# Re-ordering a two-branch feed-forward kernel: float tiles first, integer conversion on VectorE, fuse weights in four loads

**Trace summary.** How to read it: one execution, slowest core, us unless ns; L and a number is a source line. 1 busy time by engine, 2 the same in 40 slices (tenths; PEclk the granted TensorE clock), 3 DMA queues, 4 the chain that set the end, 5 groups by cost and what they waited for, 6 DMA issues and landing times.

```text
span 116.0 us, 1939 instructions; the slowest of 8 cores (113.0 to 116.0 us)
## 1 busy us (share of the span) xinstructions
PE 103.7 (89%) x716; PEld 89.9 (78%) x716; DVE 67.7 (58%) x130; ACT 49.2 (42%) x104; POOL 43.8 (38%) x60
## 2 busy tenths in 40 slices
PE   6667799999999999999999999999999980599980
PEld 4447679888888888889999999999999950478980
DVE  0565353768888884367788855768989550000552
ACT  5194163265544455486665763662652440000000
POOL 2014417354665445400000000069999999300000
PEclk9975559999999999999999999999999999679999
DMA  3999999999999999999999899500000000000211
GB/s 88 212 238 302 318 322 335 328 337 339 339 333 313 337 305 295 338 316 320 320 301 292 206 237 341 223 0 0 0 6 0 0 0 0 0 0 0 89 52 45
DMA packets 4905, 22.69 MB, mean 196 GB/s; under 512 B 672, under 2 KB 928, under 8 KB 4768
## 3 DMA queue, kind: packets, MB, share of 16 engines
q1 hardware_dynamic: 4896, 22.56, 61.9%
HBM read 22.04 MB, written 0.52 MB: 195 GB/s over the span
## 4 chain that ended last, share of the span: by engine, by line
PE 51%; DMA 20%; POOL 19%; DVE 2%; SPq 2%; issue 2%; POOLq 1%; ACT 1%; DVEq 0%
PE gate L442 13%; PE up L442 13%; PE acc_a L479 11%; DMA fraw<-in_wfuse 11%; PE acc_b L496 9%; DMA raw<-in_wA 9%; POOL flo L261 7%; POOL fraw L256 7%; POOL fhi L259 4%; PE gate L496 2%; DVE wlo L331 2%; PE gate L534 1%; PE up L534 1%; POOLq L59 1%; SPq L200 1%
## 5 line engine op out<-in xcount | busy, mean ns | idle before, releaser
L241 POOL TENSOR_SCALAR wint<-raw 128x512 f16<-128x512 int32 x28 | 18.0, 660 | 24.7 <-DMA raw<-in_wA 17.8
L331 DVE TENSOR_TENSOR wlo<-raw,whi 128x512 fp32r<-128x512 f32 x30 | 22.5, 805 | 1.6 <-ACT whi L276 1.3
L305 ACT ACTIVATE hhi<-h 128x256 fp32r<-128x256 f32 x24 | 10.0, 417 | 30.1 <-DVE h L392 30.1
L398 DVE TENSOR_TENSOR hlo<-h,hhi 128x256 fp32r<-128x256 f32 x24 | 12.9, 539 | 11.1 <-ACT hhi L305 11.1
L276 ACT ACTIVATE whi<-raw 128x512 fp32r<-128x512 f32 x30 | 16.6, 616 | 0.0
L479 PE MATMUL acc_a<-whi,hhi 128*128 128x512 f32 x28 | 12.0, 429 | 0.0
L256 POOL TENSOR_SCALAR fraw<-fraw 128x512 f32<-128x512 f32 x1 | 0.6, 622 | 28.3 <-DMA fraw<-in_wfuse 28.3
L479 PE MATMUL acc_a<-whi,hlo 128*128 128x512 f32 x28 | 11.0, 392 | 0.0
L261 POOL TENSOR_TENSOR flo<-fraw,fhi 128x512 fp32r<-128x512 f32 x7 | 9.7, 1383 | 0.6
L392 DVE SCALAR_TENSOR_TENSOR h<-up,vecs,sg 128x256 f32<-128x256 f32 x14 | 6.7, 480 | 4.8 <-PE up L442 3.3
L295 ACT ACTIVATE sg<-gate,vecs 128x256 f32<-128x256 f32 x14 | 6.5, 467 | 7.0 <-PE gate L442 4.3
(11 more groups left out here) (112 smaller groups left out, 220.9 us busy)
## 6 DMA issues: line engine op xcount, KB each, us to landing
raw<-in_wA SPq DMA_DIRECT2D x13, 768.0 KB, 12.3
raw<-in_wB SPq DMA_DIRECT2D x10, 768.0 KB, 8.5
fraw<-in_wfuse SPq DMA_DIRECT2D x1, 1792.0 KB, 12.8
xrow<-in_x SPq DMA_DIRECT2D x2, 256.0 KB, 3.4
raw<-in_wA SPq DMA_DIRECT2D x1, 512.0 KB, 6.6
lraw<-in_wlocal SPq DMA_DIRECT2D x1, 512.0 KB, 10.9
raw<-in_wA SPq DMA_DIRECT2D x1, 256.0 KB, 8.1
dsb<-in_dscale SPq DMA_DIRECT2D x1, 256.0 KB, 8.2
```

The lines of the kernel that those rows point to most:

```text
L241: pool.tensor_scalar(wint[:, t % HI, part], ints[:, part], 1.0, 1.0, ALU.mult, ALU.mult).then_inc(s_int, 1)
L305: act.activation(hhi[:, t % HB, :], h32[:, t % 2, :], ACT.Copy).then_inc(s_hhi, 1)
L331: dve.tensor_tensor(wlo[:, b % LO, part], raw[:, t % RAW, part], whi[:, t % HI, part].bitcast(F32), ALU.subtract).then_inc(s_wlo, 1)
L398: dve.tensor_tensor(hlo[:, t % HB, :], h32[:, t % 2, :], hhi[:, t % HB, :].bitcast(F32), ALU.subtract)\
```

**Starting point.**

| | before |
|---|---|
| median time | 117.03 us (116.79 to 117.27, 2 runs) |
| the profiled execution, its own time | 117.83 us |
| its span, slowest core (core 1) | 116.0 us |
| spans of the 8 cores | 113.0 to 116.0 us |
| PE busy | 103.7 us, 89% |
| VectorE busy | 67.7 us, 58% |
| ScalarE busy | 49.2 us, 42% |
| GpSimd busy | 43.8 us, 38% |
| HBM read | 22.04 MB |

**Task.**

```python
def _layernorm(x, axis=-1, eps=1e-05):
    m = jnp.mean(x, axis=axis, keepdims=True)
    v = jnp.var(x, axis=axis, keepdims=True)
    return (x - m) / jnp.sqrt(v + eps)
...
    def _L0_attn_ref(...):  # S = 128, F = 1248, G = 6
        approx_up = hidden_states @ up_w.T
        delta = hidden_states @ gate_w.T - local_point
        neg_factor = jnp.where(delta > 0, 1.0, -1.0)
        log_delta = jnp.log(jnp.abs(delta))
        keep = (jnp.abs(delta) <= 2.5)
        approx_out = approx_up @ local_approx_output.T
        for idx in range(G):
            m = idx + 1
            dterm = jnp.exp(log_delta * m - discount_factor[idx])
            if m % 2 == 1:
                dterm = dterm * neg_factor
            tmp = dterm * approx_up
            if m > 4:
                tmp = tmp * keep
            approx_out = approx_out + tmp @ fuse_weight[:, :, idx].T
        ffn_out = silu(hidden_states @ ffn_gate_w.T) * (hidden_states @ ffn_up_w.T) @ ffn_down_w.T
        return approx_out + ffn_out

    def _L0_ffn_ref(...):                     # FF = 1792, ternary int32 weights with scales
        gate_w, up_w, down_w = gate_t * gate_s[:, None], up_t * up_s[:, None], down_t * down_s[:, None]
        return (silu(x @ gate_w.T) * (x @ up_w.T)) @ down_w.T
    xn = _layernorm(x)                        # x: (2, 1024, 512) float32
    s = _L0_attn_ref(xn, ...)
    g = silu(_L0_ffn_ref(xn, ...))
    return x + s * g
```

**Patch.** The 24 tiles get one order, BBBABAABAABAABABAABAAAAB, with the local products ahead of them; these and the first B tile are written out pass by pass in the order in which operands get ready. GpSimd normalises half of the first 128 rows, splits the weights of the distance product and computes the discount factors, and has nothing to do after that. VectorE converts the gate and up weights of a whole A tile to fp16 in one operation of 1024 columns; ScalarE still converts the down weights. The opening loads the local weights in three parts and the first three tiles in thirds of 256 KB, and splits the turned rows by pairs of column blocks. The discount factors are multiplied into the Taylor terms (as ratios of neighbouring factors), so that the fuse weights are only split: the high part on ScalarE, the low part on VectorE, one piece after every second A tile, from four loads that stand between tile loads. In the last stage the Taylor products come first and the last down product after them. Warm-up products are 23 for 20, and the two that stood ahead of the first real product are gone. The four accumulators become slices of one tensor, which the turned rows use first.

The core of the diff (removed lines, all in the kernel above, are left out; so are helpers that only have other indices):

```diff
+ORDER = "BBBABAABAABAABABAABAAAAB"
+UNITS = len(ORDER)
+NTH = [ORDER[:u].count(ORDER[u]) for u in range(UNITS)]
+UNIT_A = [u for u in range(UNITS) if ORDER[u] == "A"]
+UNIT_B = [u for u in range(UNITS) if ORDER[u] == "B"]
...
+WARM = 23
+SPLIT = 3
...
+TERM_AFTER = {u: n // 2 for n, u in enumerate(UNIT_A) if n % 2 == 0}
+FUSE_AFTER = {u: n // 2 for n, u in enumerate(UNIT_A) if n % 2 == 1}
...
+LOCAL_PARTS = DISTANCE_HALVES + (PROJECTION,)
...
+            for n, part in enumerate(LOCAL_PARTS):
+                sp.dma_start(lraw[:, part], wlocal[:, part]).then_inc(s_local[n], 16)
+            def third(u, p):
+                sp.dma_start(target(u)[:, PARTS[p]], source(u)[:, PARTS[p]]).then_inc(s_part[u][p], 16)
+            third(0, 0)
+            third(0, 1)
...
+            for u in (1, 2):
+                third(u, 0)
+                third(u, 1)
+            third(0, 2)
+            sp.dma_start(target(SPLIT), source(SPLIT)).then_inc(s_raw[SPLIT % RAW], 16)
+            third(1, 2)
+            third(2, 2)
+            for u in range(SPLIT + 1, UNITS):
+                before = u - RAW
...
+                sp.dma_start(target(u), source(u)).then_inc(s_raw[u % RAW], 16)
+                if u in FUSE_AFTER and FUSE_AFTER[u] % 2 == 0:
+                    m = FUSE_AFTER[u]
+                    pieces = slice(m * H, min(m + 2, G + 1) * H)
+                    sp.dma_start(fuse_flat[:, pieces], wfuse[:, pieces]).then_inc(s_fuse[m // 2], 16)
+            sp.dma_start(dsb[:, :], dscale).then_inc(s_ds, 16)
...
+            pool.wait_ge(s_neg, 1)
+            pool.wait_ge(s_rs, 1)
+            pool.tensor_scalar(xn[:, 0, 0:HALF], xrow[:, 0, 0:HALF], negm[:, 0:1], rstd[:, 0:1], ALU.add, ALU.mult)\
+                .then_inc(s_xn_pool, 1)
+            for n, part in enumerate(DISTANCE_HALVES):
+                pool.wait_ge(s_local[n], 16)
+                pool.tensor_scalar(lhi[:, part], lraw[:, part], 1.0, 1.0, ALU.mult, ALU.mult).then_inc(s_dhi, 1)
+            for n, part in enumerate(DISTANCE_HALVES):
+                pool.wait_ge(s_dhi, n + 1)
+                pool.tensor_tensor(llo[:, part], lraw[:, part], lhi[:, part].bitcast(F32), ALU.subtract).then_inc(s_dlo, 1)
...
+            pool.tensor_tensor(minus[:, 1:G], minus[:, 1:G], vecs[:, DISC:DISC + G - 1], ALU.add).then_inc(s_pow, 1)
+            pool.wait_ge(s_pow, 3)
...
+            def fuse_high(m):
+                act.wait_ge(s_fuse[m // 2], 16)
+                act.activation(fhi[:, m, :], fraw[:, m, :], ACT.Copy).then_inc(s_fhi, 1)
...
+            for k in (1, 3):
+                act.wait_ge(s_T, k + 1)
+                act.activation(xhi[:, k, :], turned[:, k, 0:ROWS], ACT.Copy).then_inc(s_xhi_act, 1)
+            act.wait_ge(s_local[2], 16)
+            for part in PROJECTION_HALVES:
+                act.activation(lhi[:, part], lraw[:, part], ACT.Copy).then_inc(s_phi, 1)
+            weights_high(0, 0)
+            weights_high(0, 1)
+            for n in range(2):
+                act.wait_ge(s_xlo, n + 1)
+                act.activation(xhi16[:, both(n), :], turned[:, both(n), 0:ROWS], ACT.Copy, scale=XS).then_inc(s_xhi16, 1)
+            weights_high(1, 0)
+            weights_high(1, 1)
+            for u in range(UNITS):
+                coming = ORDER[u + 2] if u + 2 < UNITS else None
...
+                act.wait_ge(s_gate, u + 2)
+                act.activation(sg[:, u % 2, :], banks(u)[0][:, 0:ROWS], ACT.Silu,
+                               scale=vecs[:, GSC + NTH[u]:GSC + NTH[u] + 1] if ORDER[u] == "A" else 1.0).then_inc(s_silu, 1)
+                if coming == "B":
+                    weights_high(u + 2, 0)
+                act.wait_ge(s_free, u + 2)
+                if u >= HB:
+                    act.wait_ge(s_down, u - HB + 1)
+                act.activation(hhi[:, u % HB, :], h32[:, u % 2, :], ACT.Copy).then_inc(s_hhi, 1)
+                if coming == "A":
+                    integers_down(u + 2)
+                if coming == "B":
+                    weights_high(u + 2, 1)
+                if u < SPLIT:
+                    weights_high(u, 2)
+                if coming == "B" and u + 2 >= SPLIT:
+                    weights_high(u + 2, 2)
+                if u in FUSE_AFTER:
+                    fuse_high(FUSE_AFTER[u])
...
+            def integers(u):
+                a = NTH[u]
+                dve.wait_ge(*landed(u, 1))
...
+                dve.tensor_scalar(wint[:, a % INTS, :], raw[:, u % RAW, 0:2 * CW].bitcast(I32), 1.0, None, ALU.mult)\
+                    .then_inc(s_int, 1)
+            def fuse_low(m):
+                dve.wait_ge(s_fhi, m + 1)
+                dve.tensor_tensor(flo[:, m, :], fraw[:, m, :], fhi[:, m, :].bitcast(F32), ALU.subtract).then_inc(s_flo, 1)
...
+            def term(m):
+                old, new = up[:, (m + 1) % 2, :], up[:, m % 2, :]
+                if m:
...
+                    link(dve.scalar_tensor_tensor(out=new, in0=old, scalar=em[:, m - 1:m], in1=(near if m == 5 else delta)[:, :],
+                                                  op0=ALU.mult, op1=ALU.mult))
+                link(dve.tensor_scalar(thi[:, m, :], new, 1.0, None, ALU.mult))
+                dve.tensor_tensor(tlo[:, m, :], new, thi[:, m, :].bitcast(F32), ALU.subtract).then_inc(s_term, 1)
...
+            for k in (0, 2):
+                dve.wait_ge(s_T, k + 1)
+                dve.tensor_scalar(xhi[:, k, :], turned[:, k, 0:ROWS], 1.0, None, ALU.mult).then_inc(s_xhi_dve, 1)
+            for n in range(2):
+                dve.wait_ge(s_xhi_act, n + 1)
+                dve.wait_ge(s_xhi_dve, n + 1)
+                dve.tensor_tensor(xlo[:, both(n), :], turned[:, both(n), 0:ROWS], xhi[:, both(n), :].bitcast(F32), ALU.subtract)\
+                    .then_inc(s_xlo, 1)
+            projection_low()
+            weights_low(0, 0)
+            weights_low(0, 1)
+            local_out()
+            weights_low(1, 0)
+            weights_low(1, 1)
+            dve.wait_ge(s_vec, 16)
+            for scales in (slice(GSC, GSC + JA), slice(USC, USC + JA)):
+                dve.tensor_scalar(vecs[:, scales], vecs[:, scales], 1.0 / XS, None, ALU.mult).then_inc(s_scales, 1)
...
+            for u in range(UNITS):
+                coming = ORDER[u + 2] if u + 2 < UNITS else None
+                dve.wait_ge(s_up, u + 2)
+                dve.wait_ge(s_silu, u + 1)
+                dve.scalar_tensor_tensor(out=h32[:, u % 2, :], in0=banks(u)[1][:, 0:ROWS],
+                                         scalar=vecs[:, USC + NTH[u]:USC + NTH[u] + 1] if ORDER[u] == "A" else 1.0,
+                                         in1=sg[:, u % 2, :], op0=ALU.mult, op1=ALU.mult).then_inc(s_free, 1)
+                if u == 0:
+                    for n in range(2):
+                        dve.wait_ge(s_xhi16, n + 1)
+                        dve.scalar_tensor_tensor(out=xlo16[:, both(n), :], in0=turned[:, both(n), 0:ROWS], scalar=XS,
+                                                 in1=xhi16[:, both(n), :], op0=ALU.mult, op1=ALU.subtract).then_inc(s_xlo16, 1)
+                if coming == "A":
+                    integers(u + 2)
+                if coming == "B":
+                    weights_low(u + 2, 0)
+                dve.wait_ge(s_hhi, u + 1)
+                dve.tensor_tensor(hlo[:, u % HB, :], h32[:, u % 2, :], hhi[:, u % HB, :].bitcast(F32), ALU.subtract)\
...
+                if coming == "B":
+                    weights_low(u + 2, 1)
+                if u < SPLIT:
+                    weights_low(u, 2)
+                if coming == "B" and u + 2 >= SPLIT:
+                    weights_low(u + 2, 2)
+                if u == SPLIT:
+                    nearby()
+                if u in TERM_AFTER:
+                    term(TERM_AFTER[u])
+                if u in FUSE_AFTER:
+                    fuse_low(FUSE_AFTER[u])
...
+            def local_and_first():
+                distance, projection = banks(-1)
+                gate, up_bank = banks(0)
+                for k in range(KT):
+                    pe.wait_ge(s_dhi, k // 2 + 1)
+                    pe.wait_ge(s_xhi_act if k % 2 else s_xhi_dve, k // 2 + 1)
+                    some(distance, lhi[:, DISTANCE], xhi, k, first=(k == 0))
+                pe.wait_ge(s_dlo, 1)
+                for k in (0, 1):
+                    some(distance, llo[:, DISTANCE], xhi, k)
+                pe.wait_ge(s_xlo, 1)
+                for k in (0, 1):
+                    some(distance, lhi[:, DISTANCE], xlo, k)
+                pe.wait_ge(s_dlo, 2)
+                for k in (2, 3):
+                    some(distance, llo[:, DISTANCE], xhi, k)
+                for k in range(KT):
+                    pe.wait_ge(s_phi, k // 2 + 1)
+                    some(projection, lhi[:, PROJECTION], xhi, k, first=(k == 0))
+                pe.wait_ge(s_xlo, 2)
+                some(distance, lhi[:, DISTANCE], xlo, 2)
+                some(distance, lhi[:, DISTANCE], xlo, 3, final=True).then_inc(s_gate, 1)
```

(166 more changed lines are left out.)

333 lines of the change are left out of this document (122 added, 211 removed).

**Outcome.** Run time went down by 8.6%.

| | before | after |
|---|---|---|
| median time | 116.94 us | 106.9 us by the ratio |
| ratio | 1 | 0.9145 (0.9106 to 0.9183) |
| profiled execution, its own time | 117.83 us | 108.05 us |
| span, slowest core | 116.0 us (core 1) | 106.2 us (core 7) |
| PE, VectorE, ScalarE, GpSimd busy | 103.7, 67.7, 49.2, 43.8 us | 100.9, 72.2, 53.7, 6.1 us |

On a second chip the same kernel took 107.02 us against 117.57, ratio 0.9116 (0.9058 to 0.9175). In some executions of either kernel two or more cores are granted less clock and the time is longer, so the ratios are those of executions without that.

The account below looks back on a forecast made before the run. TensorE was taken as the bound, busy for all of 31.6 us in mid run. Gains of 5.9 us at the end and 2.0 at the opening, less 0.5 of waits, made 7.4: 117.0 - 7.4 = 109.6 us, range 107 to 113.

Parts of the forecast that it names:

- its wait of 4.5 us: Before the last stage, 93 to 100 us: TensorE waits 4.5 us for GpSimd's fuse-weight chain, which the change removes.
- what bounds the opening: 9 to 17.4 us: half clock loses 3.6 us, late operands 1.2; float tiles first and 256 KB pieces gain 2 us.
- the clock behind the wait: Last stage: 13.0 us at clock 0.88 against 11.6 for 96 products at full clock; 1.4 us lost.
- the price on VectorE: Running tiles: integer conversion of 1024 columns moved to VectorE costs at most 1.4 us a tile; waits may add 0.5 us.
- The other side of the forecast: 24 tiles: VectorE's sum passes TensorE's by a fifth, 97 us rather than 81, ending near 125; slower overall given 0.03.

**Why the prediction was right in direction and too small.**

**The main cause of the measured 10 us** is one chain: a single 1792 KB load of the fuse weights behind all tile loads (13 us), and GpSimd's 21 operations on them (21 to 24 us), which together set when the last stage may begin, near 99 us on the slowest core. With this part alone put back into the new kernel the time was that of the old one (ratio 1.003, where the new kernel had 0.912 on that chip). The forecast named this chain and its wait of 4.5 us, and both were right: the wait is 0 in the trace after.

The forecast added up 4.5 us for this wait, 1.4 for the clock behind it and 2.0 for the opening, less 0.5 for waits on VectorE: 7.4 us. On the slowest cores, in the same order, 4.5, 1.6, 3.3 and 0 were measured, 9.4 of 9.8 us of span.

**Step that failed: what bounds the opening.** The forecast took 3.6 us as lost to half clock between 9 and 17.4 us on the slowest core, and 2.0 us of that as gained. Four of the old kernel's cores ran their opening at full clock and show what the clock was worth. Core 2 (busy us of TensorE, its weight loads, VectorE, ScalarE, GpSimd; then granted clock, DMA share, GB/s), and two groups of four products on it:

```profile
9.00:13.00 4.00, 3.94 (x35) 3.36 (x33) 2.63 (x6) 2.08 (x4) 1.19 (x3) 1.00 1.04 318
...
10.60 0.63 PE L518 MATMUL up<-xhi,wint 128*128 128x128 f16 x4
11.03 0.63 PE L518 MATMUL gate<-xlo,wint 128*128 128x128 f16 x4
...
13.40 0.61 PE L442 MATMUL gate<-xhi,wint 128*128 128x256 f16 x4 [0.46 <-POOL wint L241]
13.84 0.60 PE L442 MATMUL gate<-xlo,wint 128*128 128x256 f16 x4
```

The same on core 1, the slowest, at a clock of 0.50:

```profile
10.79 0.63 PE L518 MATMUL up<-xhi,wint 128*128 128x128 f16 x4
11.22 0.63 PE L518 MATMUL gate<-xlo,wint 128*128 128x128 f16 x4
...
13.84 1.04 PE L442 MATMUL gate<-xhi,wint 128*128 128x256 f16 x4 [0.70 <-POOL wint L241]
14.66 1.06 PE L442 MATMUL gate<-xlo,wint 128*128 128x256 f16 x4
```

The old kernel does its first tile in products of 128 columns. Four of them follow each other every 0.43 us at either clock, and four of 256 columns take no longer at full clock (0.44 us). So until 13 us half clock cost nothing, and TensorE only looks busy: its 32 products give what 16 of 256 columns give in 1.8 us. Both cores then waited for the second tile's conversion, behind a load of 768 KB that landed at 12.7 us on core 2 and at 13.2 on core 1. Only from there on did half clock cost core 1 time: the next 20 products took it 4.1 us and core 2 2.2 us, 1.9 us lost and not 3.6. The new kernel did not win that back: its slowest core began at half clock too (0.59 between 9 and 13 us) and ended the running stage 2.0 us behind core 0, which was granted full clock.

What the opening did gain shows between cores at full clock. Core 2 of the old kernel ended its running stage at 92.9 us, and core 0 of the new one at 89.9: 3.0 us, on the slowest cores 3.3. By 13.4 us the new kernel's core had done the local products and four sixths of a float tile's gate and up products, 4.7 us of work, and the old one's 1.8. The opening's gain is thus operands that come in time and are used in full width: the first real products start at 7.4 to 8.9 us by core (9.2 to 9.9 before), on local weights of 0.5 MB, and float tiles follow that give TensorE 4.2 us of work for 768 KB where an integer tile gives 2.7. Loading the first tiles whole cost cores at full clock about 1.5 us, and one float tile in place of three about 2, both over different chips and so only rough.

**Step that was mis-sized: the clock behind the wait.** It was put at 1.4 us, as 13.0 us less 96 products of 256 columns at 0.12 us. Half of that work runs as 24 products of 512 columns, which follow each other every 0.227 us and not 0.24. Without the wait the stage takes 11.35 us at a clock of 1.00, in the new kernel and in the old one with only its load moved, so the clock cost 1.6 us on that core, and 1.5 to 2.9 us on 15 of 16 cores that waited 2.8 to 5.1 us.

**Step that missed: the price on VectorE.** An integer conversion of 1024 columns was put at up to 1.4 us by a subtraction of 512 columns, and 0.5 us of waits were charged. It takes 0.683 us, as long as that subtraction of 512 (0.687), and TensorE waits for VectorE nowhere in the running stage. The Trainium skill, "VectorE: DVE Perf Modes", section "Mode 2×_2P", says that an operation with one tensor and a constant may use both read ports for it and give two fp32 results a cycle, which one on two tensors can't; the trace agrees, with twice the columns in the same time.

**What the forecast did not see: how the parts hang together.** It added the end and the opening as if each could be had alone. With the fuse weights loaded last and split on GpSimd as before, the new opening gives nothing: the late load stands behind tile loads that fill the DMA engines and was issued at 65.1 us (63.2 in the old kernel), so TensorE only comes earlier to a wait of up to 6.7 us instead of 4.5. And with only the load moved ahead, in the old kernel, 4.2 us are saved and not the 6.1 of the wait and its clock: GpSimd then works beside VectorE through the float tiles, the subtractions take 1233 ns, and TensorE waits up to 2.4 us for them. The Trainium skill, "SBUF — State Buffer", section "Who interferes with whom", says that a VectorE instruction with both inputs in SBUF contends with a GpSimd instruction that reads SBUF; here 687 ns alone, 1233 ns beside it. So of the whole 4.2 us come from the load's place, and about 5.8 from the opening (3.0 to 3.3), from splitting the weights on ScalarE and VectorE in pieces between the tiles, and from the mixed order of the tiles. How the rest of about 2.5 us falls on the last two was not measured apart.

**The integer conversion on VectorE gains nothing by itself.** With it put back on GpSimd the new kernel took 107.4 us against 107.0. The other side of the forecast, VectorE as the bound at 125 us, did not come: VectorE is busy 23.7 of 31.6 us in mid run. A wait of that kind did appear in the old kernel with its load moved, where GpSimd slowed VectorE.

**What to carry to other kernels.**

Ahead of the stage that ends last, find the longest chain that feeds it and work it out as one length (here 13 us of load and 21 of GpSimd); until it is broken, whatever makes the other engines faster only lengthens the wait for it. Price an idle time of TensorE with the clock behind it, from a core that waited less, and read a stage's length from its first product to the end of its last. A busy TensorE may still do half of what it could: look at the width of its products. When work is moved ahead, look at what runs beside it there: GpSimd next to subtractions of two tensors on VectorE nearly doubled them.

**What the runs showed of the hardware.**

On one of the chips the granted clock was neither of the two levels of 1.2 and 2.4 GHz for long stretches in which TensorE never stood still. The old kernel with its load moved, core 7 there:

```profile
62.00:64.00 2.00, 2.00 (x11) 1.74 (x11) 1.52 (x3) 0.80 (x2) 1.92 (x3) 0.81 1.01 350
64.00:66.00 2.00, 2.00 (x17) 2.00 (x16) 2.00 (x3) 1.57 (x4) 1.83 (x3) 0.81 0.97 347
```

Four products of 256 columns followed each other every 0.53 us there, 0.47 us on the other chips. The kernel with the load moved took 113.05 us there and 112.29 us on the chip that held 1.00. Also not expected: waits of the same length can end differently. The last stage took 11.44 us behind 2.78 us of wait on one core and 13.08 us behind 2.80 us on another, in another execution. And products of 128 columns, each with its own weights, took 0.107 us each at a granted clock of 0.50 and of 1.00.
